# The first two token groups of a fused attention and feed-forward kernel projected side by side, keys last

### What does this kernel compute?

```python
x = x + attn(layernorm(x), W_Q, W_K, W_V, W_O, FK0, PK0, FV0, PV0, FK1, PK1, FV1, PV1)
x = x + ffn(layernorm(x), weight, bias)      # ternary-quantized weight

def attn(x, ...):
    Q_all, K_all, V_all = x @ W_Q, x @ W_K, x @ W_V   # block-triangular, 2048 -> 1536
    for tier in range(3):                              # 4, 8, 12 heads of 64
        ...
        if tier in fb:                                 # low-rank terms of tiers 0 and 1
            K = K + (h_hi @ Fk) @ Pk                   # per head, rank 8
            V = V + (h_hi @ Fv) @ Pv
        scores = Qh @ Kh.T / 8, causal
        out = softmax(scores) @ Vh
    return concat(head_outs) @ W_O

w_q = clip(round(w / (mean(abs(w)) + 1e-5)), -1, 1)
ffn = layernorm(x, gamma, beta) @ w_q.T + bias
```

### Which lines change?

Groups 0 and 1 are transposed into two `xhat` tiles that both live at once; the second lies over buffers that attention uses later. The order is T, C and Q of group 0, T, C and Q of group 1, V of group 0, then V of group 1 interleaved with the first twelve keys, then the other twelve; keys alternate between the groups, two pairs each. Weights are streamed queries', values', keys'. The twelve queries of these groups have nine staging slots, later ones a single slot as before. The first x loads have three slots and one that is used once. A store counts as done for the planning of ring loads two ticks (units) after it is issued. The loads and normalization of the next x and the passes over the feed-forward weight advance by one job a tick, not two, once group 1's C units are done. The first fills (the matmuls of the running maximum of attention 0) begin at key 5 of group 1.

```diff
@@ build_units
-    for g in range(NGRP):
+    for g in range(2):
+        for tt in range(4):
+            units += [("T", g, tt, 0), ("T", g, tt, 1)]
+        units += [("C", g, 0), ("C", g, 1)]
+        units += [("Q", g, u) for u in range(6)]
+    units += [("V", 0, tt, kd) for tt in range(4) for kd in range(3)]
+    ks = [("K", g, 2 * i + b) for i in range(6) for g in range(2) for b in range(2)]
+    vs = [("V", 1, tt, kd) for tt in range(4) for kd in range(3)]
+    for i in range(12):
+        units += [ks[i], vs[i]]
+    units += ks[12:]
+    for g in range(2, NGRP):
...
-        if g == 0:
-            units += ks + qs + vs
-        else:
-            for i in range(6):
-                units += [ks[2 * i], vs[2 * i], ks[2 * i + 1], qs[i], vs[2 * i + 1]]
+        for i in range(6):
+            units += [ks[2 * i], vs[2 * i], ks[2 * i + 1], qs[i], vs[2 * i + 1]]
...
+def q_slot(i):
+
+    if i < 12:
+        return i % 9, i // 9
+    return 0, i - 10
+
+
+X_SLOT8 = (0, 1, 2, 3, 0, 1, 2, 0)
@@ Schedule.now
-        elif e[0] == "KS":
+        elif e[0] in ("KS", "VS", "QS"):
+            self.at(2, "stored", *e)
+        elif e[0] == "stored" and e[1] == "KS":
+            e = e[1:]
             self.kstored.add((UNITS[e[1]][1], UNITS[e[1]][2]))
...
@@ Schedule.build
-        self.fill(1e9, UPOS[("Q", 1, 4)])
         f = self.fill0[0]
-        while self.un < UPOS[("T", 2, 0, 0)]:
+        while self.un < NT2:
             self.fill(1e9, self.un + 1)
             self.pump()
-            if f < self.fill0[1]:
+            if self.un > UPOS[("C", 1, 1)]:
+                self.pops = 1
+            if self.un >= UPOS[("K", 1, 5)] and f < self.fill0[1]:
                 self.fill_events(f, True)
                 f += 1
-        self.pops = 1
@@ build_nc
+    c0b = place("c0b", [128, 512], BF16, att0 + 16448)
+    c1b = place("c1b", [128, 512], BF16, w0 - 1024)
+    xhat1 = place("xhat1", [128, NFC, 512], BF16, att0 + 17472)
...
-    for i in range(1, 4):
+    for i in range(1, 3):
         xst.append(place(f"xst{i}", [128, D], F32, att0 + 8192 * (i - 1)))
-    assert att0 + 3 * 8192 <= w0
+    xst.append(place("xst3", [128, D], F32, kst0))
+    qstx = place("qstx", [128, 8, 512], BF16, kst0)
...
-            load_w(wk, wk_d, gWK)
             load_w(wq, wq_d, gWQ)
             load_w(wv, wv_d, gWV)
+            load_w(wk, wk_d, gWK)
@@ scalar engine, ring load of queries
-                    a_.wait_ge(sQS.sem, 16 * (6 * (2 * j + 1) + pr // 2 + 1))
+                    for g in range(2 * j, 2 * j + 2):
+                        q_stored(a_, QORD[("Q", g, pr // 2)])
+                    if a == 2:
+                        a_.wait_ge(tU.sem, NT2)
@@ scalar engine, evictions
                     elif u[0] == "K":
                         x = kidx(n)
+                        if x == 0:
+                            for i in range(3, 12):
+                                q_stored(a_, i)
                         if x >= 2:
                             a_.wait_ge(gG[x % 2].sem, x // 2)
...
-                        i = 6 * u[1] + u[2]
-                        if i > 0:
-                            a_.wait_ge(sQS.sem, 16 * i)
-                        _inc(a_.activation(qst[:], bank[:], AF.Copy, scale=0.125), evB[n % 2])
+                        i = QORD[u]
+                        s, turn = q_slot(i)
+                        if turn > 0:
+                            a_.wait_ge(sQS[s].sem, 16 * turn)
+                        _inc(a_.activation(q_view(i), bank[:], AF.Copy, scale=0.125), evB[n % 2])
```

More of the change, by code:

```diff
@@ L132 @@
 NP4 = UPOS[("O", 12, 0)]
+NT2 = UPOS[("T", 2, 0, 0)]
+KORD = {u: i for i, u in enumerate(u for u in UNITS if u[0] == "K")}
+QORD = {u: i for i, u in enumerate(u for u in UNITS if u[0] == "Q")}
+def q_slot(i):
[3 more added lines that the diff above has]
+X_SLOT8 = (0, 1, 2, 3, 0, 1, 2, 0)
 def fills_of(a):
@@ L243, in now @@
             self.staged = True
-        elif e[0] == "KS":
+        elif e[0] in ("KS", "VS", "QS"):
+            self.at(2, "stored", *e)
+        elif e[0] == "stored" and e[1] == "KS":
+            e = e[1:]
             self.kstored.add((UNITS[e[1]][1], UNITS[e[1]][2]))
-        elif e[0] == "VS":
-            self.vstored.add(e[1])
-        elif e[0] == "QS":
+        elif e[0] == "stored" and e[1] == "VS":
+            self.vstored.add(e[2])
+        elif e[0] == "stored":
+            e = e[1:]
             self.qstored.add((UNITS[e[1]][1], UNITS[e[1]][2]))
@@ L281, in pump @@
                 a = self.ql
-                free = a < NQ or self.ns > self.step0[a - NQ + 1] - 1
+                free = self.un >= NT2 if a == 2 else a < NQ or self.ns > self.step0[a - NQ + 1] - 1
                 g = 2 * (a // NPAIR) + 1
@@ L300, in use @@
         if kind == "x":
-            after = e + 4 if e == 4 else e + 1
-            xs = [[("X", after, 0)], [("X", after, 1)]] if e == 4 or e >= 8 else [[], []]
+            after = {4: 7, 5: None, 6: None, 7: 8}.get(e, e + 1)
+            xs = [[("X", after, 0)], [("X", after, 1)]] if after else [[], []]
             self.jobs += [[("L1", e, 0)], [("L1", e, 1)], [("L2", e)], [], []]
@@ L317, in unit_done @@
         if kind == "K":
-            while self.gjobs and NPAIR * UNITS[self.gjobs[0][0]][1] + UNITS[self.gjobs[0][0]][2] < NPAIR * u[1] + u[2] - 1:
+            while self.gjobs and KORD[UNITS[self.gjobs[0][0]]] < KORD[u] - 1:
                 self.difference()
@@ L417, in build @@
                 self.add("L4", e - 1, 1)
-                self.add("X", e + 3, 0)
-                self.add("X", e + 3, 1)
+                if e < 4:
+                    self.add("X", e + 3, 0)
+                    self.add("X", e + 3, 1)
         self.xe = 4
-        self.fill(1e9, UPOS[("Q", 1, 4)])
         f = self.fill0[0]
-        while self.un < UPOS[("T", 2, 0, 0)]:
+        while self.un < NT2:
             self.fill(1e9, self.un + 1)
             self.pump()
-            if f < self.fill0[1]:
+            if self.un > UPOS[("C", 1, 1)]:
+                self.pops = 1
+            if self.un >= UPOS[("K", 1, 5)] and f < self.fill0[1]:
                 self.fill_events(f, True)
                 f += 1
-        self.pops = 1
         for _ in range(8):
@@ L622, in build_nc @@
     c1 = place("c1", [128, 512], BF16)
+    c0b = place("c0b", [128, 512], BF16, att0 + 16448)
+    c1b = place("c1b", [128, 512], BF16, w0 - 1024)
+    xhat1 = place("xhat1", [128, NFC, 512], BF16, att0 + 17472)
+    assert att0 + 17472 + 16384 + 1024 <= w0
+    c0s, c1s, xhats = (c0, c0b), (c1, c1b), (xhat, xhat1)
     xst = [place("xst0", [128, D], F32)]
     xh = place("xh", [128, 4, D], BF16)
+    kst0 = sb_at
     kst = place("kst", [128, 2, 512], F32)
@@ L627, in build_nc @@
     dbf = place("dbf", [128, 2, 512], BF16)
+    kst1 = sb_at
     khat = place("khat", [128, NPAIR, 128], F32)
@@ L631, in build_nc @@
     st1 = sb_at
-    for i in range(1, 4):
+    for i in range(1, 3):
         xst.append(place(f"xst{i}", [128, D], F32, att0 + 8192 * (i - 1)))
-    assert att0 + 3 * 8192 <= w0
+    xst.append(place("xst3", [128, D], F32, kst0))
+    qstx = place("qstx", [128, 8, 512], BF16, kst0)
+    assert kst0 + 8192 <= kst1
     wo = place("wo_sb", [128, WOCOLS], BF16, w0)
@@ L672, in build_nc @@
     sDS = [C("sDS0"), C("sDS1")]
-    sQS = C("sQS"); sVS = [C("sVS0"), C("sVS1")]
+    sQS = [C(f"sQS{i}") for i in range(9)]; sVS = [C("sVS0"), C("sVS1")]
     sK = [C(f"sK{i}") for i in range(NK)]
@@ L688, in build_nc @@
     gN7 = [C(f"gN7{i}") for i in range(4)]
-    x_slot = [e % 4 if e < 8 else 0 for e in range(len(XUSES))]
+    x_slot = [X_SLOT8[e] if e < 8 else 0 for e in range(len(XUSES))]
+    x_was = [max((i for i in range(e) if x_slot[i] == x_slot[e]), default=None) for e in range(len(XUSES))]
     x_turn = [sum(1 for i in range(e) if x_slot[i] == x_slot[e]) for e in range(len(XUSES))]
@@ L702, in kidx, with q_view, q_stored @@
     def kidx(n):
-        return NPAIR * UNITS[n][1] + UNITS[n][2]
+        return KORD[UNITS[n]]
+    def q_view(i):
+        s = q_slot(i)[0]
+        return qst[:] if s == 0 else qstx[:, s - 1, :]
+    def q_stored(eng, i):
+        s, turn = q_slot(i)
+        eng.wait_ge(sQS[s].sem, 16 * (turn + 1))
     with nc.Block() as blk:
@@ L716, in _ @@
                     if x_turn[u] > 0:
-                        was, o = XUSES[u - 4 if u <= 8 else u - 1]
+                        was, o = XUSES[x_was[u]]
                         sp.wait_ge({"x": vL4, "w1": vW1, "w2": vW2}[was].sem, 2 * o + half + 1)
@@ L739, in _ @@
                     g, u = UNITS[n][1:]
+                    i = QORD[UNITS[n]]
                     sp.wait_ge(evB[n % 2].sem, n // 2 + 1)
@@ L742, in _ @@
                         d_q[2 * u:2 * u + 2, :, 256 * g:256 * (g + 1)].rearrange("r p t -> p r t"),
-                        qst[:].rearrange("p (r t) -> p r t", r=2)), sQS, 16)
+                        q_view(i).rearrange("p (r t) -> p r t", r=2)), sQS[q_slot(i)[0]], 16)
```

(28 more changed lines are left out.)

### What does the profiler show before the change?

How to read it: one execution, slowest core, us unless ns; L and a number is a source line. 1 busy time by engine, 2 the same in 40 slices (tenths; PEclk the granted TensorE clock), 3 DMA queues, 4 the chain that set the end, 5 groups by cost and what they waited for, 6 DMA issues and landing times.

```text
span 2785.1 us, 50152 instructions; the slowest of 8 cores (2754.1 to 2785.1 us)
## 1 busy us (share of the span) xinstructions
PE 2289.8 (82%) x11826; PEld 959.7 (34%) x11826; DVE 1705.0 (61%) x3170; ACT 1317.5 (47%) x2433; POOL 669.1 (24%) x1184
## 2 busy tenths in 40 slices
PE   2596797887788898889888879587989989998868
PEld 1253343342333344233333323122333333333323
DVE  4314575657667666877678877576676767684020
ACT  1021343433445454456554545355657576766432
POOL 3212242531221332122212212012121212121243
PEclk8798898997899899899989989688999999998979
DMA  9948374763643553343256752943425343433232
GB/s 217 159 66 141 108 168 105 150 138 92 151 99 83 122 93 81 107 103 84 69 130 167 175 145 80 209 144 96 120 84 132 92 118 100 116 108 77 91 85 89
DMA packets 279774, 326.85 MB, mean 117 GB/s; under 512 B 88192, under 2 KB 245072, under 8 KB 273360
## 3 DMA queue, kind: packets, MB, share of 16 engines
q1 hardware_dynamic: 155600, 187.40, 26.5%
q10 hardware_dynamic: 110592, 101.20, 14.6%
q0 software_dynamic: 13312, 35.03, 7.7%
HBM read 265.71 MB, written 75.89 MB: 123 GB/s over the span
## 4 chain that ended last, share of the span: by engine, by line
PE 53%; DMA 15%; DVE 11%; issue 9%; ACT 6%; POOL 5%; ACTq 1%; SPq 1%; DVEq 0%; POOLq 0%
PE o_ps L1149 12%; PE s_ps L1056 10%; PE pb L1047 8%; PE m_ps L1071 6%; PE pb L1002 5%; PE pb L1025 4%; PE pb L966 4%; DVE mpart L1431 3%; DMA rb<-d_rd 3%; DMA d_dk<-dbf 2%; DMA d_rd<-drc 2%; PE pb L983 2%; DMA xst<-x_seq 2%; POOL dbf L866 2%; POOL khat L869 2%
## 5 line engine op out<-in xcount | busy, mean ns | idle before, releaser
L1431 DVE TENSOR_REDUCE mpart<-m_ps 128x1 f32<-128x512 f32 (+1 forms) x1536 | 945.4, 652 | 389.1 <-PE m_ps L1071 383.4
L1071 PE MATMUL m_ps<-kring,qb 64*128 64x512 bf16 (+1 forms) x1728 | 560.6, 391 | 192.3 <-DVE mpart L1431 128.0
L1278 ACT ACTIVATE pt<-s_ps 128x512 bf16<-128x512 f32 (+1 forms) x672 | 396.3, 590 | 446.1 <-PE s_ps L1056 422.6
L1056 PE MATMUL s_ps<-qb,dring 64*128 64x512 bf16 (+3 forms) x1920 | 591.8, 368 | 14.7 <-ACT pt L1278 6.4
L1149 PE MATMUL o_ps<-pt,vring 128*65 128x512 bf16 (+3 forms) x1920 | 565.9, 379 | 45.7 <-POOL pt L882 23.0
L1280 ACT ACTIVATE pt<-s_ps 128x512 bf16<-128x512 f32 (+1 forms) x672 | 395.5, 589 | 85.5 <-PE s_ps L1056 82.6
L966 PE MATMUL pb<-xhat,wk_sb 128*128 128x512 bf16 x1056 | 288.8, 397 | 50.4 <-ACT kst L1219 23.0
L913 POOL TENSOR_TENSOR x<-part,x 128x512 f32<-128x512 f32 x128 | 162.8, 1273 | 538.1 <-ACT part L1248 538.1
L1047 PE MATMUL pb<-wf_sb,xnt 128*128 128x512 bf16 x1024 | 272.8, 396 | 21.8 <-ACT xnt L1255 21.8
L1002 PE MATMUL pb<-wv_sb,xhat 128*128 128x512 bf16 (+1 forms) x1344 | 285.4, 346 | 1.0 <-ACT kst L1219 1.0
L1056 PEld LDWEIGHTS s_ps<-qb,dring 64*128 64x128 bf16 x1920 | 138.8, 94 | 403.4 <-issue 382.5
(11 more groups left out here) (95 smaller groups left out, 2012.5 us busy)
## 6 DMA issues: line engine op xcount, KB each, us to landing
xst<-x_seq SPq DMA_DIRECT2D x64, 512.0 KB, 5.8
xst<-wft SPq DMA_DIRECT2D x64, 512.0 KB, 5.6
vring<-d_v ACTq DMA_DIRECT2D x240, 130.0 KB, 2.5
kring<-d_k ACTq DMA_DIRECT2D x240, 128.0 KB, 2.7
dring<-d_dk ACTq DMA_DIRECT2D x240, 128.0 KB, 3.0
x<-x_seq SPq DMA_DIRECT2D x16, 1024.0 KB, 5.6
x<-fbias POOLq DMA_DIRECT2D x16, 1024.0 KB, 9.0
out_own<-x SPq DMA_DIRECT2D x16, 1024.0 KB, 4.2
```

The lines of the kernel that those rows point to most:

```text
L1056: return t.matmul(s_ps[:, h, q0:512], dring[64 * h:64 * h + 64, x % ND, 128 * (c % 4):128 * (c % 4) + 128], qb[64 * h:64 * h + 64, a % NQ, ...
L1071: return t.matmul(m_ps[:, h, 0:width], qb[64 * h:64 * h + 64, a % NQ, 128 * s:128 * s + 128], kring[64 * h:64 * h + 64, x % NK, 0:width], ...
L1278: _inc(a_.activation(pt[:, k % NP, 0, q0:512], s_ps[:, 0, q0:512], AF.Exp), aE)
L1431: inst = v.tensor_reduce(mpart[:, 4 * h + s, p:p + 1], m_ps[:, h, 0:plain], AX.X, ALU.max)
```

### How fast was the old version?

| | before |
|---|---|
| median of 3 runs | 2801.16 us (2796.48 to 2802.49) |
| the profiled execution | 2786.63 us |
| its span on the slowest core | 2785.1 us |
| PE busy | 2289.8 us (82%) |
| DVE busy | 1705.0 us (61%) |
| ACT busy | 1317.5 us (47%) |
| POOL busy | 669.1 us (24%) |
| PE busy from 0 to 150 us | 14.71, 22.15 and 29.67 us of each 50 |
| PE busy from 150 to 300 us | 45.60, 46.48 and 25.66 us of each 50 |
| DMA share from 0 to 150 us | 1.01, 1.07 and 0.72 |

### Did it help?

The kernel needs nearly the same time, 0.5% more.

The changed kernel takes 2812.29 us, median of 5 runs (2811.0 to 2816.66). The ratio is 1.005, 95% interval 1.0033 to 1.0067: slower by half a per cent, about 14 us.

The account below looks back on a forecast made before the run. The prediction took TensorE to be held before attention by waits on key evictions, first weights and the first query load. Removing 57 us and giving back 21 us nets 36: 2801 - 36 = 2765, stated as 2766 us, range 2745 to 2795.

Parts of the forecast that it names:

- What bounds the stretch: Before the first score matmul at 307.14 us: TensorE is held by what surrounds it; removing waits saves 57.1 us, net 36.
- four waits: TensorE before attention: 23.0 and 11.4 us on key evictions, 19.1 us for first weights, 22.7 us for first query load.
- key evictions: Before attention: 34.4 us in which PSUM waits for the difference of two keys before, taken out of the weight-streaming time.
- the first query load: Before attention: a 22.7 us wait behind a query store, expected to go because queries are stored long before being read.
- the wait for the first weights: At the start of the weight stream: 19.1 us, left unchanged because query weights take the keys' place.
- The keys at the end: Last twelve keys, no other unit between them: 10.7 us a pair against TensorE's 7.2, giving back 21 us.
- The way to slower: All 24 keys keep 15.6 us a pair, attention starts near 337 us, kernel about 2831 us; chance of slower 0.07.
- The rest of the kernel: Everything behind the first score matmul runs in the same order, so a saving before it reaches the end nearly whole.

### Why was the prediction wrong?

I forecast 2766 us, 36 us less; the kernel took 2812.29 us, ratio 1.005 to the kernel before.

**The main cause.** The new order issues all eight value stores of the first two groups from 149 to 268 us on core 7 (161 to 307 us in the kernel before, on the same core), together with loads of the next x, the first ring loads and the stores of the first keys. And for their bytes the value stores are dear work for the DMA engines: each writes 390 KB in 1536 pieces of 260 B. Between 150 and 180 us such a store took 18.5 us to land and the queue that carries the stores filled 105% of the 16 engines' time while they moved 76 GB/s. Evictions of values wait for these stores, and VectorE's steps on the keys wait for key stores in the same queue, so TensorE waits longer. Shown by changing only the layout, so that a store writes 128 rows of 3120 B: the first score of attention moved from 318.8 to 289.3 us in the changed kernel, but only from 300.3 to 294.0 us in the kernel before. Of the difference between the two orders, 18.5 us, nothing is left; it becomes 4.7 us the other way. The whole times with that layout are 0.9725 (0.9665 to 0.9785) and 0.9731 (0.9683 to 0.978) of the kernel before, and these intervals are as wide as the loss itself: they agree with its being gone and don't prove it, and show no gain of the order to speak of. The first scores are of single profiled executions; the two kernels with rows ran on one chip, on which the kernel before took 2823.65 us and not 2802.49. With the layout two things changed at once, larger pieces and a store whose rows lie side by side in DRAM; no run tells them apart.

The Trainium skill, "DMA: Bandwidth & Descriptors", section Specifications, gives 512 B as the least transfer for full rate and names a read-modify-write below it. This trace agrees in the direction, though no run shows the read-modify-write itself: at 260 B a value store landed in a median of 7.9 us on core 7 of the kernel before between 500 and 1750 us, and at 3120 B in 3.7 us.

**What bounds the stretch (the step that failed).** The small pieces account for 18.5 + 4.7 = 23 us of the first score; the forecast 36 us don't appear even without them. I said that TensorE was held by four waits, and summed those that the change removes: 57 us. On the mean of eight cores key evictions and the first query load cost 47.1 us before and 4.8 us after. What failed was to take the removal of a wait for the removal of its cause. Those waits were transfers that hadn't landed, the DMA engines were busy for 0.78 to 0.81 of the first 309 us on every core before, and the order takes no work from them. New waits of 22.3 us on value evictions, 14.5 on a query, 13.9 on a fill (3.1 before) and 6.2 at the end (1.0 before) stood where the old had been. With the values in rows in both kernels it's the same: key evictions and the first query load fall from 45.3 to 0.8 us, but idle time in all only from 105.2 to 100.4. Moving waits about confirmed it: with the ring loads held back until half of the keys were done the query wait went to zero and the key wait rose from 4.8 to 37.2 us; with only the fills, the first matmuls of attention 0, four keys later their 13.9 us went and 15.1 came back on keys; with both the ring loads and the loads of the next x held back the keys began 16 us sooner and the first score came at 317.0 us.

**The weights.** I left the wait for the first weights, 19.1 us on one core, as it was, and put its change at nothing. As a mean of eight cores it grew from 18.8 to 23.3 us, and with the values in rows, on one chip, from 18.2 to 27.1. That queries come first and wait for their weights up to three times is what the list shows; why it costs more stays open.

**The first query load.** I counted 22.7 us on one core as gone, as a load that stands behind a query store. That reading was short: on that core a query store of 8.3 us stood ahead of it, but for 17.4 of the 22.7 us the load itself was in flight, one of fourteen ring loads issued between 260 and 279 us. The chain of the kernel before:

```profile
251.92 8.32 DMA d_q<-qst
...
262.38 17.40 DMA qb<-d_q
```

The wait is gone there. But the two earliest query loads now stand in ScalarE's order amid the query evictions, and wait there 17.4 us on core 7 until a store lands that itself stood behind x loads. They stop the evictions: 14.5 us of TensorE's time. Two units of delay in the plan are too few for a store that takes 12 us. With the ring loads held back until half of the keys were done this wait was zero, but the first score came no sooner: 319.6 us.

**The keys at the end.** I gave back 21 us, at 10.7 us a pair of keys. Over the last twelve keys they took 8.1 us a pair, so this term should have been 6 x (8.1 - 7.2) = 5 us. Key stores landed there in 1.9 us, and in 9.6 us between 200 and 250 us. That the term was too large offset a part of the loss between 150 and 270 us, which my sum passed over; that is luck and no merit.

**The way to slower** that I named, 24 keys at 15.6 us a pair, didn't come so: in the changed kernel, from the first key unit to the first score there were 145.6 us, 12.1 us a pair, on a mix of waits. But it named the collision of x loads and stores, which is a part of what happened. Its price of 2831 us was too high.

**The rest of the kernel** I took as unchanged, and that holds as far as the runs tell: the first score is 18.5 us later and the time about 14 us longer.

### What carries over to other kernels?

A wait on a store is a wait on the DMA engines: before an order is changed to take it away, look at their share in that stretch and at the bytes that they move for it. A high share with few GB/s, and many packets under 512 B, was the sign here that the same work would wait somewhere else; make the pieces larger first, on the side of the stores. And a load that must wait for a store doesn't belong in the order of an engine that empties PSUM, unless the store is sure to have landed.

### What did the runs show of the hardware?

- Small pieces cost far more in stores than in loads here. Core 0 of the kernel before, and the kernel before with the values in rows, from section 3 of their pages (packets, MB, share of 16 engines' span; q1 carries SyncE's loads and stores, q10 the ring loads):

```profile
q1 hardware_dynamic: 155600, 187.40, 26.5%
q10 hardware_dynamic: 110592, 101.20, 14.6%
```

```profile
q1 hardware_dynamic: 110544, 187.40, 23.0%
q10 hardware_dynamic: 202752, 101.20, 16.3%
```

  The stores lose 45,056 packets and 0.265 x 2785.1 - 0.230 x 2741.7 = 107 us of all 16 engines, 3.4 us for each of 32 stores (I had put it at 9 before the layout was changed). The ring loads gain 92,160 packets of 260 B, twice as many, and only 0.163 x 2741.7 - 0.146 x 2785.1 = 40 us; a value ring load lands in 3.0 us instead of 2.5.
- In a crowded stretch other transfers pay for it as well: in the 30 us from 150 us on, x loads of 512 KB took a median of 11.1 us to land beside small-piece stores (two loads) and 5.0 us without them (four). Over the whole of the kernel before there is no such difference: 5.8 and 5.7 us.
- Where TensorE idled more its granted clock was lower: in the 50 us from 150 us on, on core 7, it was 0.86 with 36.2 us busy in the changed kernel, 0.97 with 44.7 in the kernel before, and 1.00 with 45.1 in the changed kernel with the values in rows.
